# A graph layer's first stage: node rows stored block by block, four slots for turned blocks, six table blocks placed early

### What is the reference?

```python
h = jnp.maximum(_layernorm(x, axis=-1), 0.0)
xj0, xj1 = _split(h[col])                      # col = dst
m0, m1 = _tp(xj0, xj1, e0, e1, wm000, wm011, wm101, wm110)
d0, d1 = _lin(xj0, xj1, lm0, lm1)
agg = segment_sum(_merge(m0 + d0, m1 + d1), row, num_segments=N)   # row = src
u0, u1 = _tp(x0, x1, a0, a1, wu000, wu011, wu101, wu110)           # x0, x1 from h; a0, a1 from agg
ud0, ud1 = _lin(x0, x1, lu0, lu1)
out = x + h + _merge(u0 + ud0, u1 + ud1)
```

### What does the change do?

The rows of h are stored to DRAM block by block, ahead of each block's turned copy, instead of whole behind block 12. hT and h1T have four slots instead of two. The rectified blocks 0 to 3 are made ahead of the first list, and table blocks 0 to 5 are turned behind lists 0 and 1; the other 19 are spread behind lists 2 to 23. The store and reload of the group numbers (gblk) stands behind blocks 13 and 15 instead of ahead of block 0. In the second stage GpSimd, ScalarE and VectorE wait for an index or record load only at the first group that it serves.

```diff
-        h0T_stored = [sem(f"h0T_stored{i}") for i in range(2)]
+        TURNS = 4
+        h0T_stored = [sem(f"h0T_stored{i}") for i in range(TURNS)]
...
-        hT = eb("hT", [M0, 2, B])
-        h1T = eb("h1T", [V, 2, B])
+        hT = eb("hT", [M0, TURNS, B])
+        h1T = eb("h1T", [V, TURNS, B])
...
-        FIRST_RELU = 1
+
+        FIRST_RELUS = 4
+        FIRST_TURNS = (1, 6)
 
         def relus_after(i):
-            return [b for b in range(NB) if FIRST_RELU + b // 2 == i]
+            return [b for b in range(FIRST_RELUS, NB) if (b - FIRST_RELUS) // 2 == i]
...
         def turned_after(i):
 
-            return [b for b in range(NB) if 2 + b * (NL - 2) // NB == i]
+            if i < 2:
+                return list(range(FIRST_TURNS[0] * i, FIRST_TURNS[i]))
+            rest = NB - FIRST_TURNS[1]
+            return [FIRST_TURNS[1] + k for k in range(rest) if 2 + k * (NL - 3) // rest == i]
...
-                sp.wait_ge(s["gblk_ready"], 1)
...
-                sp.wait_ge(s["gblk_loaded"], 16)
...
                 for b in range(NB):
-                    slot = b % 2
+                    slot = b % TURNS
+                    sp.wait_ge(s["h_ready"], 2 * b + 2)
+                    for r0, r1 in SPLITS:
+                        sp.dma_start(hv[r0:r1, b, :], h_sb[r0:r1, b, :]).then_inc(s["h_stored"], 16)
+                        sp.dma_start(tv[r0:r1, b, ZH:TW], h_sb[r0:r1, b, M0:D]).then_inc(s["vectors_stored"], 16)
                     sp.wait_ge(s["hT_copied"], 2 * b + 2)
                     sp.dma_start(h0t_dram[b, :, :], hT[:, slot, :]).then_inc(h0T_stored[slot], 16)
                     sp.wait_ge(s["tab_copied"], b + 1)
                     for r0, r1 in SPLITS:
                         sp.dma_start(tv[r0:r1, b, 0:ZH], tab[r0:r1, b % TABS, 0:ZH]).then_inc(tab_stored[b % TABS], 16)
-                    if b == 12:
-                        sp.wait_ge(s["h_ready"], 2 * NB)
-                        for r0, r1 in SPLITS:
-                            sp.dma_start(hv[r0:r1, :, :], h_sb[r0:r1, :, :]).then_inc(s["h_stored"], 16)
-                            sp.dma_start(tv[r0:r1, :, ZH:TW], h_sb[r0:r1, :, M0:D]).then_inc(s["h_stored"], 16)
...
                 def copy_turned(b):
-                    slot = b % 2
+                    slot = b % TURNS
                     act.wait_ge(s["h_turned"], b + 1)
-                    if b >= 2:
-                        act.wait_ge(s["tab_ready"], b - 1)
-                        act.wait_ge(h0T_stored[slot], 16 * (b // 2))
+                    if b >= TURNS:
+                        act.wait_ge(s["tab_ready"], b - TURNS + 1)
+                        act.wait_ge(h0T_stored[slot], 16 * (b // TURNS))
...
+                act.wait_ge(s["norm_ready"], 1)
+                for b in range(FIRST_RELUS):
+                    relu(b)
                 for i in range(NL):
                     copy_sums(i)
                     if i > 0:
                         stage_list(i - 1)
                     for b in relus_after(i):
-                        act.wait_ge(s["norm_ready"], 1)
                         relu(b)
...
                 for g in range(NG):
                     slot, turn = g % NSLOT, g // NSLOT
-                    pool.wait_ge(q["indices_made"], load_of(g) + 1)
+                    if g in LOADS:
+                        pool.wait_ge(q["indices_made"], load_of(g) + 1)
...
-                    act.wait_ge(recs_loaded[load_of(g)], 16)
+                    if g in LOADS:
+                        act.wait_ge(recs_loaded[load_of(g)], 16)
...
-                    dve.wait_ge(recs_loaded[load_of(g)], 16)
+                    if g in LOADS:
+                        dve.wait_ge(recs_loaded[load_of(g)], 16)
```

More of the change, by code:

```diff
@@ L107, in gnn_layer @@
             "lists_built", "combos_marked", "products_by_pool_built", "lists_summed", "sums_copied_out", "lists_turned", "lists_staged", "means_ready", "squares_ready", "std_ready",
-            "norm_ready", "h_ready", "h_stored", "gblk_ready", "gblk_stored", "gblk_loaded", "ranked", "rows_spread",
+            "norm_ready", "h_ready", "h_stored", "vectors_stored", "gblk_ready", "gblk_stored", "gblk_loaded", "ranked", "rows_spread",
             "U_zeroed", "U_loaded", "U_scaled", "U_ready", "h_turned", "hT_copied", "tab_ready", "tab_copied", "x_added")}
-        h0T_stored = [sem(f"h0T_stored{i}") for i in range(2)]
+        TURNS = 4
+        h0T_stored = [sem(f"h0T_stored{i}") for i in range(TURNS)]
         early = ExitStack()
@@ L277, in _ @@
                         sp.dma_start(tv[r0:r1, b, 0:ZH], tab[r0:r1, b % TABS, 0:ZH]).then_inc(tab_stored[b % TABS], 16)
-                    if b == 12:
-                        sp.wait_ge(s["h_ready"], 2 * NB)
-                        for r0, r1 in SPLITS:
-                            sp.dma_start(hv[r0:r1, :, :], h_sb[r0:r1, :, :]).then_inc(s["h_stored"], 16)
-                            sp.dma_start(tv[r0:r1, :, ZH:TW], h_sb[r0:r1, :, M0:D]).then_inc(s["h_stored"], 16)
-                sp.wait_ge(s["h_stored"], 64)
+                    if b == 13:
+                        sp.wait_ge(s["gblk_ready"], 1)
+                        sp.dma_start(gblk_dram.rearrange("j p -> p j"), gsm_i[:, :], allow_slow_non_contiguous=True
+                                     ).then_inc(s["gblk_stored"], 16)
+                    if b == 15:
+                        sp.wait_ge(s["gblk_stored"], 16)
+                        sp.dma_start(gblk_i[0:1, :], gblk_dram.rearrange("j p -> (j p)").rearrange("(o n) -> o n", o=1)
+                                     ).then_inc(s["gblk_loaded"], 16)
+                sp.wait_ge(s["gblk_loaded"], 16)
+                sp.wait_ge(s["h_stored"], 32 * NB)
+                sp.wait_ge(s["vectors_stored"], 32 * NB)
                 for i in range(TABS):
                     sp.wait_ge(tab_stored[i], 32 * ((NB + TABS - 1 - i) // TABS))
-                for i in range(2):
-                    sp.wait_ge(h0T_stored[i], 16 * ((NB + 1 - i) // 2))
+                for i in range(TURNS):
+                    sp.wait_ge(h0T_stored[i], 16 * ((NB + TURNS - 1 - i) // TURNS))
             @block.gpsimd
@@ L498, in multiply_block @@
                         pe.wait_ge(s["tab_copied"], b - 1)
-                    h0, h1, to = hT[:, slot, :], h1T[:, slot, :], psTab[0:B, slot, :]
+                    h0, h1, to = hT[:, b % TURNS, :], h1T[:, b % TURNS, :], psTab[0:B, slot, :]
                     thirds = to[:, 0:3 * D].rearrange("p (i f) -> p i f", i=3)
```

### What does the profiler show before the change?

How to read it: one execution, slowest core, us unless ns; L and a number is a source line. 1 busy time by engine, 2 the same in 40 slices (tenths; PEclk the granted TensorE clock), 3 DMA queues, 4 the chain that set the end, 5 groups by cost and what they waited for, 6 DMA issues and landing times. The chain is left out here.

```text
span 1153.3 us, 23794 instructions
## 1 busy us (share of the span) xinstructions
PE 1015.3 (88%) x7538; PEld 863.4 (75%) x7538; DVE 956.2 (83%) x1620; ACT 730.0 (63%) x2040; POOL 896.1 (78%) x755
## 2 busy tenths in 40 slices
PE   0389988387998899899899899989999999999998
PEld 0389978387998898898899888975666666666665
DVE  8989862477977787778778787867999999999997
ACT  4425322565766666676666666626888888888884
POOL 2058867577777777777777777749999999999996
PEclk9979999599999999999999999996999999999998
DMA  6011432998666666666666666643333333333330
GB/s 161 0 31 46 119 85 61 136 256 237 181 179 178 180 183 179 180 178 181 178 181 179 180 179 181 183 122 76 85 84 85 84 84 84 84 84 84 84 85 9
DMA packets 96173, 148.48 MB, mean 129 GB/s; under 512 B 54281, under 2 KB 71876, under 8 KB 96092
## 3 DMA queue, kind: packets, MB, share of 16 engines
q0 software_dynamic: 29440, 100.86, 31.0%
q1 hardware_dynamic: 66652, 46.62, 18.3%
HBM read 134.42 MB, written 13.01 MB: 128 GB/s over the span
## 5 line engine op out<-in xcount | busy, mean ns | idle before, releaser
L767 POOL DMA_INDIRECT Z<-table,idx x434 | 424.6, 978 | 134.3 <-issue 119.4
L823 PE MATMUL G_part<-Z,O 128*125 128x192 f32 x1736 | 462.6, 349 | 68.5 <-DVE G L856 42.6
L823 PEld LDWEIGHTS G_part<-Z,O 128*125 128x125 f32 x1736 | 265.1, 193 | 81.8 <-issue 44.8
L824 PE MATMUL G_part<-Z,O 128*125 128x96 f32 x1736 | 314.2, 263 | 0.0
L824 PEld LDWEIGHTS G_part<-Z,O 128*125 128x125 f32 x1736 | 312.2, 192 | 0.0
L794 ACT ACTIVATE O<-node_numbers,rec_all 128x250 f32<-128x250 f32 x434 | 194.5, 495 | 181.4 <-PE G_part L824 181.3
L972 ACT ACTIVATE pairs<-agg,hs 125x64 f32<-125x64 f32 x784 | 201.7, 337 | 0.0
L797 ACT ACTIVATE O<-O,one 128x500 f32<-128x500 f32 x217 | 154.5, 712 | 7.1
L1137 POOL TENSOR_TENSOR q<-hs,agg 125x1024 f32<-125x1024 f32 x75 | 142.3, 1924 | 13.7 <-ACT agg L960 11.5
L838 DVE TENSOR_TENSOR rv<-Z,rec_all 128x192 f32<-128x192 f32 x217 | 77.7, 358 | 88.7 <-DMA Z<-table,idx 85.0
L844 DVE SCALAR_TENSOR_TENSOR Z<-Z,rec_all 128x160 f32<-128x160 f32 x434 | 146.0, 377 | 0.0
(11 more groups left out here) (168 smaller groups left out, 1374.3 us busy)
## 6 DMA issues: line engine op xcount, KB each, us to landing
hb<-h0t_dram SPq DMA_DIRECT2D x50, 500.0 KB, 6.0
Z<-table,idx POOLq DMA_INDIRECT x434, 3.5
table<-tab SPq DMA_DIRECT2D x25, 154.0 KB
hx_sb<-in_x SPq DMA_DIRECT2D x1, 1750.0 KB
h_dram<-h_sb SPq DMA_DIRECT2D x1, 1750.0 KB
hs<-h_dram SPq DMA_DIRECT2D x25, 70.0 KB
out<-res SPq DMA_DIRECT2D x25, 70.0 KB
rec_dram<-zeros SPq DMA_DIRECT2D x1, 1302.0 KB, 7.3
```

Source lines behind the costliest of these rows:

```text
L767: pool.indirect_dma_start(Z[:, slot, j, 0:TW], None, table, bass.IndirectOffsetOnAxis(ap=idx[:, t:t + 1], axis=0)).then_inc(gathered[slot] ...
L823: pe.matmul(to, of, Z[:, slot, j, 0:GW], start=j == 0, stop=False)
L824: last = pe.matmul(to[:, M0:D], of, Z[:, slot, j, TW:ZW], start=False, stop=j == GT - 1)
```

### How fast was the old version?

| what | value |
|---|---|
| median of 3 runs (lowest to highest) | 1150.78 us (1150.3 to 1153.76) |
| profiled execution, its time | 1155.16 us |
| profiled execution, its span | 1153.3 us |
| PE / DVE / ACT / POOL busy | 1015.3 / 956.2 / 730.0 / 896.1 us |
| first stage ends | 207.97 us |
| second stage's gathers | 210.5 to 766.3 us |

### What was expected?

TensorE was taken to set the first stage's pace from 77 to 148 us. Savings of 6.2, 4.8 and 0.8 us, less 2 us for the early chain, gave 9.8 us: likeliest 1141 us, range 1136 to 1148 us.

### Faster or slower?

New time over old: 0.988, so faster.

The changed kernel took 1138.15 us (median of 4 runs, 1135.74 to 1142.49); the kernel before took 1152.27 us in its 4 runs. The ratio is 0.988 with an interval of 0.9841 to 0.9918, so the change makes the kernel about 1.2% faster. The profiled execution took 1138.47 us with a span of 1136.6 us, against 1155.16 and 1153.3 us.

A forecast was written before the change was run, and what follows sets the result against it.

The forecast's parts named there:

- The stall behind block 12: First stage: the big store of h delayed a turned copy; small stores and four slots remove 6.2 us.
- Table blocks in front of the last list: First stage: behind list 3, 18 turned blocks instead of 22 before the last list's end, 4 x 1.2 = 4.8 us less.
- The tail: End of first stage: no sum of x between the last scatters, 0.8 us less.
- The price of the early chain: First stage: early blocks chained at 3.4 us each delay list 2, block 4's copy waits for GpSimd; 2 us taken off.
- The waits: Second stage, GpSimd's 434 gathers: the gap is the same with or without waits, so dropping satisfied waits saves nothing.
- The third stage: Third stage: untouched by the change.
- The other side: First stage: early chain delays lists 2 to 4 by over 12 us, stores slow scatters; then 1156 us; slower 0.04.

### Why was the prediction right, and where it was off?

The forecast was 1141 us, faster, from 9.8 us less in the first stage. Measured were 1138.15 us, and 14.84 us less in the first stage. The main cause of the outcome lies on TensorE's path in the first stage, in three parts: the stall behind block 12, where a turned copy waited for its slot behind the long store of h, is gone (6.18 us); four table blocks fewer stand between list 2 and the last list (6.2 us, less 2.1 us for their early chain); and TensorE's clock did not fall again ahead of list 3 (3.94 us with what goes with it). The first and the third came with four slots alone: with nothing else put into the kernel before, the first stage ended 10.13 us sooner, and the kernel took 1141.85 us in its one run.

The forecast had the first two parts and not the third. That the time came out only 2.85 us below 1141 us is in part luck: the forecast counted from 1150.78 us, and the kernel before took 1152.27 us beside the changed one, which hides 1.5 us of the 5 us that the sum lacked.

**The stall behind block 12.** Forecast: 6.2 us, between turned lists that stood 11.31 us apart instead of 5.13 us. Measured: all of it, 6.18 us; every list with a block now takes 5.13 us. In the kernel before TensorE idled 4.46 us of it, waiting for the turned copy; the rest is work at a lower clock (granted 0.50 from 154 to 157 us, and 4.58 us for the next list's sum instead of 3.66 us). The forecast gave this to "the small stores and four slots" together. The runs take them apart: the kernel before with four slots alone has no stall, with the long store still holding the queue for 11 us; the changed kernel with the long store back, but four slots, took 1140.59 us and has none; the changed kernel with two slots and small stores took 1138.65 us and has none. Each alone is enough, and having both adds nothing that was measured. By the Trainium skill, "DMA: Bandwidth & Descriptors", section "Queues, rings and completion order", the descriptors of one ring are consumed in order. The traces agree as far as they show it: the small store issued at 147.30 us, right behind the long one, let go of its waiter at 152.59 us, while such a store's median from issue to landing was 1.8 us.

**Table blocks in front of the last list.** Forecast: four blocks fewer at 1.2 us, 4.8 us. The count was right and the price too low: this term was mis-sized. 1.2 us is what is left of 5.13 us after the list's sum and its transpose. The kernel after has lists with a block at 5.13 us and four without at 3.58 us, so a block costs 1.55 us and four of them 6.2 us. The sum's 3.66 us of busy time overlap the transpose (a sum that began at 144.87 us, and the transpose's weights at 148.26 us), so busy times subtracted from a cycle give too little.

With the blocks put back to their old places the changed kernel took 1142.3 us and its first stage ended 5.26 us later: 6.2 us for the four blocks and 1.04 us in the tail, less 1.98 us for the early chain. From list 1 turned to list 24 turned that kernel takes 120.18 us, and so does the kernel before with four slots alone. The small stores and the later store of the group numbers, in which the two differ there, so gain nothing on TensorE's path.

**The tail.** Forecast: 0.8 us for a sum of x that no longer stands between the last scatters. Measured: from list 24's transpose to the stage's end 12.49 us before and 11.86 us after, 0.63 us.

**The price of the early chain.** Forecast: 3.4 us per block at low clock, list 2 later than 59.91 us, a wait of block 4's table copy for GpSimd's first sum of x; 2 us in all. Measured: 3.5 us for a block at low clock, list 2's sum at 65.18 us, a wait of 5.47 us. But that wait cost nothing on TensorE's path, as the sum of list 2 covered it: TensorE was busy for all 6.00 us from 65 to 71 us. The price is the later start. List 2 of the kernel after is turned at 74.61 us, against 72.50 us with four slots alone and the old places: 2.1 us. In the three other kernels with early blocks it is turned at 75.20 to 75.93 us, so the price goes up to 3.4 us from trace to trace. The forecast took its 2 us without working them out from the chain; that they came near is luck.

**What the forecast lacked.** With only the four slots put into the kernel before, the first stage ended at 197.84 us, 10.13 us sooner, of which the stall is 6.18 us. The other 3.94 us lie ahead of it: list 1 is turned 0.66 us earlier, and list 1 to list 2 takes 7.32 us instead of 10.60 us, since TensorE's granted clock stayed at 1.00 (2.4 GHz) where it fell to 0.50 (1.2 GHz) before. List 3's sum took 3.66 us and not 5.74 us. The forecast had no term for the clock of that stretch. So the sum is 6.18 + 6.2 + 0.63 - 2.1 + 3.94 = 14.85 us, against 14.84 us measured. The parts are differences between single traces, so that they add up is no check of their causes.

Why the clock fell there is open. Both traces of the kernel before have the fall (list 3's sum 5.74 and 5.83 us), and none of the six other traces has list 3 at low clock. In the kernel before TensorE had waited 1.90 us for the turned copy of block 0 just ahead of the fall. The four kernels with early blocks have no such wait: TensorE goes from list 2's sum straight on to the next products. Two other kernels have the table blocks at their old places, the same wait and no fall, so the early blocks are not what it takes. But four slots change nothing that TensorE does up to that list, and their trace differs from the first: its first two sums took 10.11 us together, and 10.22 us in the changed kernel with the old places, against 9.15 and 9.20 us in the two traces with the fall. The clock also came back at another time during list 2's sum: it was granted at 0.75 and 0.70 from 64 to 66 us in the two traces with the fall, and at 1.00 in the two without. With two traces on either side, chance is not excluded. If it was chance, the four slots alone are worth the 6.18 us of the stall; that the early blocks keep the clock up, by taking away the wait, would fit their four traces and isn't shown.

**The waits.** Forecast: nothing from dropping satisfied waits in the second stage, since the gap of 0.30 us stands ahead of gathers with and without one. Measured: 589.83 us from the first stage's end to the third stage's first sum over both kinds, in the kernel before and after alike; with the waits put back the changed kernel took 1139.24 us. This stretch takes 588.1 to 590.6 us over the eight traces, so the equal figures are in part chance, and a saving or a loss below some 2 us would not be seen.

**The third stage.** Untouched as forecast; it was 1.86 us shorter in this trace. Over all eight traces it takes 353.1 to 356.0 us from its first sum of both kinds; the second trace of the kernel before has 353.2 us and the changed kernel with two slots 356.0 us, so this is no effect of the change.

**The other side.** The forecast named the early chain delaying lists 2 to 4 by over 12 us. It delayed list 1's turning by 3.6 us; from list 2 on the kernel was ahead.

### What carries over to other kernels?

A buffer that is freed by a store in a shared queue is only as free as the longest transfer ahead of it: count the slots against the time that the longest one holds the queue, here 11 us of queue against a cycle of 5.13 us, which two slots didn't bridge and four did. Here either more slots or cutting the long store into pieces was enough; take the cheaper one, and measure each part alone to learn what it is worth. Price a piece of work by comparing a cycle that has it with one that lacks it, not by subtracting busy times. And compare the granted clock of a stretch in both traces before a difference is put down to the schedule.

### What did the runs show of the hardware that was not expected?

In the kernel before TensorE's granted clock was 0.50 from 56 to 64 us, where it had stood idle behind list 1's sum until 59.91 us, and list 2's sum took 6.20 us instead of 3.66 us; 1.9 us of waiting for block 0's copy at 66.4 us were followed by a second fall in both traces of the kernel before, and by none in the two others with the same schedule of blocks. The Trainium skill, "TensorE: Matmul & The Clock Gate", section "What's actually happening", has the clock depend on how busy TensorE has been recently. The fall in the idle stretch agrees with that (granted clock 0.50 at 56 to 60 us, with TensorE idle); the same short wait with two outcomes shows that the wait alone doesn't tell.

A satisfied semaphore wait on GpSimd had no price that could be measured: 434 gathers had a median of 0.95 us and a gap of 0.30 us with and without it.
